# Normalising on ScalarE, division in token rows, and a new order of the front's passes

**Profile.** How to read it: one execution, slowest core, us unless ns; L and a number is a source line. 1 busy time by engine, 2 the same in 40 slices (tenths; PEclk the granted TensorE clock), 3 DMA queues, 4 the chain that set the end, 5 groups by cost and what they waited for, 6 DMA issues and landing times.

```text
span 1774.2 us, 32744 instructions
## 1 busy us (share of the span) xinstructions
PE 1429.4 (81%) x9906; PEld 1083.5 (61%) x9906; DVE 1026.7 (58%) x2701; ACT 831.9 (47%) x1417; POOL 692.0 (39%) x1275
## 2 busy tenths in 40 slices
PE   5999977527995368999999999999999884329991
PEld 4777765427995145666666666666666553319991
DVE  3676664331223655778777777887777774422224
ACT  3433322103553234667666666666666652105550
POOL 5887678863553122222211122222121001745551
PEclk9999998758998568999999999999999996559996
DMA  6600000006774301111111100111110000136774
GB/s 197 280 1 1 1 13 25 27 29 188 226 230 144 107 30 51 39 46 44 44 44 44 35 24 30 44 44 44 44 44 16 16 1 10 52 103 212 226 224 147
DMA packets 94846, 138.85 MB, mean 78 GB/s; under 512 B 13955, under 2 KB 71819, under 8 KB 92706
## 3 DMA queue, kind: packets, MB, share of 16 engines
q1 hardware_dynamic: 84050, 120.32, 21.5%
q0 software_dynamic: 9088, 16.88, 2.7%
q10 hardware_dynamic: 1616, 0.53, 0.1%
HBM read 88.71 MB, written 50.79 MB: 79 GB/s over the span
## 4 chain that ended last, share of the span: by engine, by line
PE 47%; DVE 6%; ACT 4%; issue 3%; DMA 3%; POOL 3%; SPq 0%; ACTq 0%; POOLq 0%; DVEq 0%
PE banks L1158 11%; PE banks L1173 11%; PE banks L1133 11%; PE banks L663 4%; PE banks L673 4%; POOL sorted L595 3%; ACT work L1268 3%; PE banks L1180 2%; DVE x L861 2%; PE banks L1139 2%; DVE m_rec L1394 1%; PE banks L1198 1%; DMA shared<-mixed 1%; DVE m_own L1394 1%; ACT q_rec L1263 1%
## 5 line engine op out<-in xcount | busy, mean ns | idle before, releaser
L1268 ACT ACTIVATE work<-banks 128x1024 f32<-128x1024 f32 x384 | 377.7, 1024 | 99.6 <-PE banks L1158 98.7
L1394 DVE TENSOR_REDUCE m_rec<-banks 128x2 fp32r<-128x512 f32 x512 | 335.0, 684 | 74.3 <-PE banks L1133 73.2
L1363 POOL TENSOR_SCALAR parts<-shared,headmask 96x256 fp32r<-96x256 f32 x256 | 117.5, 475 | 463.5 <-PE banks L1139 346.0
L706 ACT ACTIVATE work<-banks,work 128x256 f32<-128x256 f32 x312 | 147.7, 473 | 203.2 <-PE banks L663 203.2
L1133 PE MATMUL banks<-wide,q_rec 96*128 96x512 f32 x512 | 227.9, 453 | 5.3 <-DVE m_rec L1394 4.6
L602 POOL DMA_INDIRECT mixed<-shared,row_index x156 | 153.3, 983 | 168.2 <-DVE shared L836 140.6
L1394 DVE TENSOR_REDUCE m_own<-banks 128x2 fp32r<-128x512 f32 x256 | 170.0, 686 | 49.2 <-PE banks L1133 48.7
L673 PEld LDWEIGHTS banks<-work 128*128 128x128 f32 x1248 | 187.6, 192 | 15.8
L663 PE MATMUL banks<-xn,work 128*128 128x256 f32 x624 | 189.2, 388 | 0.0
L673 PE MATMUL banks<-work 128*128 128x128 f32 x1248 | 188.7, 275 | 0.0
L1158 PE MATMUL banks<-q_rec,wide 128*128 128x256 f32 x1024 | 176.7, 295 | 10.4 <-ACT q_rec L1263 6.5
(11 more groups left out here) (252 smaller groups left out, 2403.4 us busy)
## 6 DMA issues: line engine op xcount, KB each, us to landing
work<-in_experts SPq DMA_DIRECT2D x78, 578.0 KB, 4.0
sorted<-shared SPq DMA_DIRECT2D x16, 1032.0 KB, 17.0
xb<-sorted SPq DMA_DIRECT2D x78, 129.0 KB
shared<-mixed SPq DMA_DIRECT2D x16, 512.0 KB, 3.9
shared<-draft_k SPq DMA_DIRECT2D x48, 128.0 KB, 2.6
shared<-draft_q SPq DMA_DIRECT2D x48, 128.0 KB, 2.6
shared<-draft_rq SPq DMA_DIRECT2D x48, 128.0 KB, 2.6
draft_k<-splits SPq DMA_DIRECT2D x16, 256.0 KB, 2.0
```

The source lines that it names most:

```text
L706: nc.scalar.activation(b.h[:, n % 2, m, :], bank[:, m, 0:SLOTS], ACT.Gelu, bias=b.wb[:, n % DEPTH, 1024 + m:1025 + m]).then_inc(s["z_gelu" ...
L1268: nc.scalar.activation(b.p[:, k.slot("unit", P_SLOTS), :].rearrange("p (a n) -> p a n", a=2), bank[:, st:st + 2, :], ACT.Exp, scale=SCALE) ...
L1363: ins = nc.gpsimd.tensor_scalar(b.k_own[0:QK, 4 * g + h, :], b.k_parts[:, g, 0:SEQ], b.headmask[0:QK, h:h + 1], 1.0, ALU.mult, ALU.mult)
L1394: nc.vector.reduce_max(cols[:, t, at:at + 2 * step:step], src.rearrange("p (a n) -> p a n", a=2), AX.X).then_inc(s["s_free"], 1)
```

**Starting point.**

| what | value |
|---|---|
| median of three runs | 1776.5 us (1774.45 to 1776.52) |
| the profiled execution's own time, and its span | 1776.04 us, 1774.2 us |
| PE busy | 1429.4 us, 81% |
| DVE busy | 1026.7 us, 58% |
| ACT busy | 831.9 us, 47% |
| POOL busy | 692.0 us, 39% |
| POOL, second to ninth slice of 40 (44.4 us each) | 8 8 7 8 6 7 8 6 tenths |
| PEclk, the same slices | 9 9 9 9 8 7 5 8 tenths |

**Computes.**

```python
x = x + 0.5 * ffn(layernorm(x))                  # first net:  three layers of +-1 weights, 512-512-128
x = x + linear_attention(layernorm(x))           # 32 heads of 4 features
x = x + 0.5 * ffn(layernorm(x))                  # second net: the same weights
x = x + 0.5 * experts(layernorm(x))              # top 2 of 8 experts
x = x + attention(layernorm(x))
x = x + 0.5 * experts(layernorm(x))

def linear_attention(x):
    q, k, v = split(relu(x @ Wqkv.T))            # per head
    vk = einsum('bnhe,bnhd->bhed', pad_ones(v), k)
    o = einsum('bhed,bnhd->bnhe', vk, q)
    return (o[..., :4] / (o[..., 4:] + 1e-15)).reshape(B, N, C) @ Wp.T + bp
```

**Change tried.** Three things are done together. The normalising instructions move from GpSimd to ScalarE, as one activation with scale and bias on each tile; the statistics shrink from 13 to 8 GpSimd instructions on a chunk, with `bn_aggr` on VectorE. The linear attention's numerators and denominators are made with tokens in the partitions: a denominator stands once for each head (32 columns, in place of 128), and a transpose (`l_flip`, through ScalarE) turns the quotient for the projection. The passes' order is new: B chunks 0 and 1 run as passes 6 and 8, between the last A chunks, and `l_xn` and `g_rows` stand later in the list.

```diff
-A_AT = tuple(range(NCH))
-B_AT = tuple(range(NCH, 2 * NCH))
+A_AT = (0, 1, 2, 3, 4, 5, 7, 9)
+B_AT = (6, 8, 10, 11, 12, 13, 14, 15)
-STATS_OPS = 13
+STATS_OPS = 8
...
-        late = {14: ((1, 2), (1, 3), (1, 4)), 15: ((1, 5), (1, 5), (1, 5)), 13: ((2, 0), (2, 1), (2, 2))}
+        late = {14: ((1, 3), (1, 4), (2, 5)), 15: ((1, 5), (1, 5), (1, 5)), 13: ((2, 0), (2, 1), (2, 2))}
...
         yield "stat", CHUNK_OF[n], layer
-        yield ("l_xn" if layer == 1 else "g_rows"), CHUNK_OF[n], 0
+    def rows(n):
+        yield ("l_xn" if n in A_AT else "g_rows"), CHUNK_OF[n], 0
...
         yield "mid", n, 3
         yield from side(n, 3)
+        if 0 < n < PASSES - 1:
+            yield from rows(n - 1)
...
# front_tensor
-                    mm = pe.matmul(out[:, 256 * half:256 * half + 256], b.kv[:, t, 0:P], b.kv[:, t, P:3 * P],
+                    mm = pe.matmul(out[:, KVW * half:KVW * half + KVW], b.kv[:, t, 0:P], b.kv[:, t, P:P + KVW],
...
-            rhs = b.qT[:, SEQ * e:SEQ * e + SEQ]
-            pe.matmul(out[:, SEQ:2 * SEQ], b.kvm[:, e, P:2 * P], rhs, start=True, stop=True)
-            pe.matmul(out[:, 0:SEQ], b.kvm[:, e, 0:P], rhs, start=True, stop=True).then_inc(s["dve_full"], 1)
+            for j in range(2):
+                t = 2 * e + j
+                mm = pe.matmul(out[:, KVW * j:KVW * j + KVW], b.qT[:, P * t:P * t + P], b.kvm[:, e, :], start=True, stop=True)
+            mm.then_inc(s["dve_full"], 1)
+        elif what == "l_flip":
+            pe.wait_ge(s["dve_free"], DVE_TURN["l_num", c, 1] + 1)
+            for t in range(CT):
+                mm = pe.transpose(out[:, P * t:P * t + P], b.ratio[:, t, :], b.ident[:, :])
+            mm.then_inc(s["act_full"], 1)
...
# front_scalar
+    def normalised(out, t):
+        return nc.scalar.activation(out, b.x[:, t, :], ACT.Identity, bias=b.ln[:, 0, t:t + 1], scale=b.ln[:, 4, t:t + 1])
+    def stats_are_in(c, layer):
+        act.wait_ge(s["stat"], STATS_OPS * (STAT_TURN[c, layer] + 1))
...
+        if what == "xn":
+            stats_are_in(CHUNK_OF[c], 0 if c in A_AT else 2)
...
+            for j in range(CT):
+                ins = normalised(b.xn[:, j, :], CT * CHUNK_OF[c] + j)
+            ins.then_inc(s["xn_ready"], 1)
...
+        elif what == "g_rows":
+            stats_are_in(c, 3)
...
+            for j in range(CT):
+                t = CT * c + j
+                ins = nc.scalar.activation(b.xrow2[:, c % 2, j, :, 0:C], b.x[:, t:t + 1, :].to_broadcast([P, 2, C]),
+                                           ACT.Identity, bias=b.ln[:, 0, t:t + 1], scale=b.ln[:, 4, t:t + 1])
...
# front_gpsimd: stat has 8 instructions; the normalising ones are gone
-                nc.gpsimd.tensor_scalar(b.xrow2[:, c % 2, j, :, 0:C], b.x[:, t:t + 1, :].to_broadcast([P, 2, C]),
-                                        b.ln[:, 0, t:t + 1], b.ln[:, 4, t:t + 1], ALU.subtract, ALU.mult)
...
# front_vector
+            v.wait_ge(s["bn_part"], CT * (BN_TURN[c, e] + 1))
+            for t in range(CT * c, CT * c + CT):
+                nc.vector.bn_aggr(b.mv[:, t, :], b.bn[:, t, :]).then_inc(b.bn_done, 1)
...
-            nc.vector.reciprocal(b.den[:, half], b.den[:, half]).then_inc(s["inv"], 1)
+            nc.vector.reciprocal(b.den[:, e, :, :], b.den[:, e, :, :]).then_inc(s["inv"], 1)
```

More of the change, by code:

```diff
@@ L34 @@
 NE = 8
+LH = 32
+KVW = C + LH
 NH = 16
@@ L145 @@
 FRONT_SEMS = ["stat", "xn_ready", "xt_full", "x_hi", "x_split", "z_full", "z_hi", "z_split", "y_full", "y_copied",
-              "yt_full", "y_added", "l_xn", "biased", "act_full", "act_free", "dve_full", "dve_free", "den", "inv"]
+              "yt_full", "y_added", "l_xn", "biased", "bn_part", "tagged", "act_full", "act_free", "dve_full", "dve_free", "den", "inv"]
 FFN_XT, FFN_Y, ACT_BANK, DVE_BANK = 4, 5, 6, 7
-ACT_EVENTS = ("l_turn", "l_kv", "l_q", "g_turn")
+ACT_EVENTS = ("l_turn", "l_kv", "l_q", "l_flip", "g_turn")
 DVE_EVENTS = ("l_sum", "l_num", "l_proj", "g_lg", "g_rank")
-STATS_OPS = 13
+STATS_OPS = 8
 def front_order():
@@ L157, in front_order @@
         for step, slot, what, e in ((2, 0, "l_turn", 0), (2, 1, "l_kv", 0), (2, 2, "l_kv", 1), (2, 3, "l_q", 0),
-                                    (2, 4, "l_sum", 0), (3, 0, "l_num", 0), (3, 2, "l_num", 1), (3, 4, "l_proj", 0)):
+                                    (2, 4, "l_sum", 0), (3, 0, "l_num", 0), (3, 1, "l_num", 1), (3, 3, "l_flip", 0),
+                                    (3, 4, "l_proj", 0)):
             beside.setdefault((a + step, slot), []).append((what, c, e))
     for c, at in enumerate(B_AT):
-        late = {14: ((1, 2), (1, 3), (1, 4)), 15: ((1, 5), (1, 5), (1, 5)), 13: ((2, 0), (2, 1), (2, 2))}
+        late = {14: ((1, 3), (1, 4), (2, 5)), 15: ((1, 5), (1, 5), (1, 5)), 13: ((2, 0), (2, 1), (2, 2))}
         for (step, slot), what in zip(late.get(at, ((2, 0), (2, 2), (2, 4))), ("g_turn", "g_lg", "g_rank")):
@@ L202, in front_order @@
         yield from side(n, 2)
+        if n == PASSES - 1:
+            yield from rows(n - 1)
         if n + 1 < PASSES:
@@ L212, in front_order @@
     yield from turn_y(PASSES - 1)
+    yield from rows(PASSES - 1)
     yield from side(PASSES, 5)
@@ L300, in front_tensor @@
         elif what == "l_num":
-            pe.wait_ge(s["act_free"], ACT_TURN["l_q", c, 0] + 1)
-            rhs = b.qT[:, SEQ * e:SEQ * e + SEQ]
-            pe.matmul(out[:, SEQ:2 * SEQ], b.kvm[:, e, P:2 * P], rhs, start=True, stop=True)
-            pe.matmul(out[:, 0:SEQ], b.kvm[:, e, 0:P], rhs, start=True, stop=True).then_inc(s["dve_full"], 1)
+            if e == 0:
+                pe.wait_ge(s["act_free"], ACT_TURN["l_q", c, 0] + 1)
+            for j in range(2):
[7 more added lines that the diff above has]
+            mm.then_inc(s["act_full"], 1)
         elif what == "l_proj":
+            pe.wait_ge(s["act_free"], ACT_TURN["l_flip", c, 0] + 1)
             for t in range(CT):
-                mm = pe.matmul(out[:, P * t:P * t + P], b.ratio[:, P * t:P * t + P], b.wp0[:, :], start=True, stop=True)
+                mm = pe.matmul(out[:, P * t:P * t + P], b.ratioT[:, P * t:P * t + P], b.wp0[:, :], start=True, stop=True)
             mm.then_inc(s["dve_full"], 1)
@@ L340, in front_scalar @@
             src = bank[:, ACT_BANK, :]
-        if what == "turn_x":
+        if what == "xn":
+            stats_are_in(CHUNK_OF[c], 0 if c in A_AT else 2)
+            if c > 0:
+                act.wait_ge(s["xt_full"], c)
+            for j in range(CT):
+                ins = normalised(b.xn[:, j, :], CT * CHUNK_OF[c] + j)
+            ins.then_inc(s["xn_ready"], 1)
+            if c == 0:
+                act.wait_ge(b.loaded["ffn"], 16 * b.n_loads["ffn"])
+                act.wait_ge(b.signs, 5)
+                nc.scalar.activation(b.k1[:, :, :], b.k1u[:, :, :], ACT.Identity, bias=b.sc[:, 12:13],
+                                     scale=b.sc[:, 10:11]).then_inc(b.weights_ready, 1)
+        elif what == "l_xn":
+            stats_are_in(c, 1)
+            if c > 0:
+                act.wait_ge(s["act_full"], ACT_TURN["l_turn", c - 1, 0] + 1)
+            for j in range(CT):
+                ins = normalised(b.l_xn[:, j, :], CT * c + j)
+            ins.then_inc(s["l_xn"], 1)
+        elif what == "g_rows":
+            stats_are_in(c, 3)
+            if c == 0:
+                act.wait_ge(b.cleared, 16 * CLEARS)
+            if c > 1:
+                act.wait_ge(m[f"rows_{(c - 2) % RING}"], 128 * ((c - 2) // RING + 1))
+                act.wait_ge(s["act_full"], ACT_TURN["g_turn", c - 2, 0] + 1)
+            for j in range(CT):
+                t = CT * c + j
+                ins = nc.scalar.activation(b.xrow2[:, c % 2, j, :, 0:C], b.x[:, t:t + 1, :].to_broadcast([P, 2, C]),
+                                           ACT.Identity, bias=b.ln[:, 0, t:t + 1], scale=b.ln[:, 4, t:t + 1])
+            ins.then_inc(m["xn_ready"], 1)
+        elif what == "turn_x":
             act.wait_ge(s["xt_full"], c + 1)
@@ L360, in front_scalar @@
             nc.scalar.activation(b.qT[:, :], src, ACT.Relu).then_inc(s["act_free"], 1)
+        elif what == "l_flip":
+            nc.scalar.copy(b.ratioT[:, :], src).then_inc(s["act_free"], 1)
         elif what == "g_turn":
@@ L371, in stat @@
         tiles = slice(CT * c, CT * c + CT)
-        mean, diff, var, spare, r, t = (b.ln[:, k, tiles] for k in range(6))
-        even, odd = b.bn[:, tiles, 0:3], b.bn[:, tiles, 3:6]
+        shift, whole, minus, t, r = (b.ln[:, k, tiles] for k in range(5))
+        mean, var = b.mv[:, tiles, 0], b.mv[:, tiles, 1]
         pool.wait_ge(b.bn_done, CT * (BN_TURN[c, layer] + 1))
-        nc.gpsimd.tensor_tensor(mean, even[:, :, 1], odd[:, :, 1], ALU.add).then_inc(done, 1)
-        nc.gpsimd.tensor_tensor(diff, even[:, :, 1], odd[:, :, 1], ALU.subtract).then_inc(done, 1)
@@ L377, in stat @@
-        nc.gpsimd.tensor_tensor(var, even[:, :, 2], odd[:, :, 2], ALU.add).then_inc(done, 1)
+        nc.gpsimd.tensor_scalar(whole, var, LN_EPS, None, ALU.add).then_inc(done, 1)
```

(61 more changed lines are left out.)

**After the run.** New time over old: 1.0166, so slower.

The changed kernel takes 1803.45 us (median of four runs, 1801.98 to 1804.83), against 1775.47 us before (median of four): ratio 1.0166 with a 95% interval of 1.0137 to 1.0195, so slower, clear of the noise, though by less than 2%. The forecast was 1737 us, faster. The profiled execution took 1801.98 us, its span is 1799.8 us.

The account below looks back on a forecast made before the run. The prediction took TensorE to bound the front up to about 225 us and GpSimd behind that. Its terms, 27 + 8 + 8 - 4 = 39 us, came off 1776.5 to give 1737.5; it predicted 1737 us, from 1706 to 1762.

Parts of the forecast that it names:

- TensorE bounds the first net, GpSimd the second: Front: up to about 225 us TensorE busy 41.9 of 45 us; behind that GpSimd busy 34.1 of 40 us.
- Less work on GpSimd: Later front: a GpSimd chunk falls from 22 to 13 us, a pass to 16 to 17; five chunks save 27 us.
- the early second-net chunks: Two second-net chunks scatter where GpSimd gets idle, and linear attention fills TensorE in the passes they stretch: 8 us saved.
- the shorter tail: Last chunk's addition to last scatter's end, 35 us: about 5 waiting for older scatters and 3 of copies' excess go, 8 saved.
- ScalarE's wait for statistics: Mid-pass, ScalarE waits in order for statistics with TensorE's banks behind it: about 0.5 us in each of eight passes, 4 lost.
- the strongest way to a slower kernel: Each ScalarE wait for statistics, about 5 us, holds TensorE fully in all 16 passes: 80 us lost, about 1813 us; slower 0.04.
- ScalarE has room: Later front: ScalarE's part costs it less than 0.60 us for each tile, and it is busy 17 of 45 us.
- Narrower sums and added transposes about cancel: In passes bound by TensorE, narrower sums and the added transposes about cancel; no time counted.
- The new order helps: Setting two second-net chunks early uses GpSimd's idle time and fills TensorE with linear attention; counted as 8 us saved.

**Why the prediction was wrong.**

The main cause: the normalising was put into ScalarE's program order ahead of the evictions (the instructions that empty TensorE's banks) that TensorE waits for. With the same instructions on the same engine, only moved behind the four evictions of `first`, the kernel took 1736.4 us; as changed it took 1803.5, before 1775. So the place costs 67 us, and turns a gain of 2.2% into a loss of 1.7%. With the better place the forecast's 1737 us would have held, with 44.7 us gained where 43 were forecast and 6.0 lost up to pass 8 where 4 were. The pass numbers below are those of the front's 16 passes.

- *TensorE bounds the first net, GpSimd the second.* Right. In the kernel before, TensorE waited 39.9 us in 270 to 410 us for the rows that GpSimd normalised, and in the changed kernel 4.9 us for ScalarE's (below: engine, its line, whom it waited for, us in total, times, longest). The danger lay in the first half, where a wait of TensorE lengthens the pass.

```profile
PE banks L312 <- POOL shared L447: 39.9, 5, 15.8
...
PE banks L330 <- ACT shared L394: 4.9, 1, 4.9
```

- *Less work on GpSimd and the early second-net chunks bring 27 + 8 = 35 us in passes 9 to 15; the shorter tail, from the last chunk's addition to the last scatter's end, brings 8.* Right in size, as a sum: with the normalising moved behind the evictions, these passes took 129.3 us in place of 165.6 (36.3 gained) and the tail 26.4 in place of 34.8 (8.4). No run shows how the 36.3 divide between the two terms. In the changed kernel these passes still stalled, and took 143.0.
- *ScalarE's wait for statistics costs 0.5 us in each of eight passes, 4 us.* This is the step that failed, by its size. Up to the end of pass 8 the changed kernel lost 59.5 us, with passes of 21.1 us at 24.5 to 31.1; the better place brought 53.6 of them back, and the 6.0 left are near the 7.3 that the token rows alone, on the kernel before, lost up to there. The mechanism was named, as the strongest way to a slower kernel, with a chance of 0.04. That its 1813 us came within 10 of the measured time is partly luck: it charged 5 us to each of 16 passes, where the loss lies in passes 0 to 8 and passes 9 to 15 got shorter. Three things were left out of the 0.5 us. First, `bn`, aggregation and GpSimd's chain are one serial path that starts late: in the pass looked at, ScalarE stood still for 5.1 us with two banks behind it that TensorE had filled. The Trainium skill, "PSUM — Partial Sum Buffer", section "Engine vs sequencer instructions", calls ScalarE's queue strictly first in, first out; the trace agrees, with an eviction taken at 110.1 us whose matmuls had ended by 104.7. Second, TensorE lost not the gap alone: behind a gap of 6.1 us its granted clock was 0.63 on the mean of 8 us. Third, even without a wait the normalising's own 1.65 us stood ahead of evictions. With the first layernorm's statistics made a pass earlier the kernel took 1766.7 us, 37 us less: passes 0 to 2 fell by 26.4 us, but passes 3 to 7 by only 6.1, and these fell by 23.0 more with the new place. So in passes 3 to 7 most of the loss stayed without any wait for statistics, from the place alone: in a pass looked at, TensorE's gap was 3.1 us in place of 1.6, and six us at the half clock (0.50) followed.
- *ScalarE has room, 17 of 45 us busy.* True and beside the point: in the run with the better place it was busier than in the slow kernel, 44.2 against 33.5 of 85 us, and TensorE ran better.
- *Narrower sums and added transposes about cancel.* Not quite: the token rows alone made the kernel before slower by 0.27% (0.12 to 0.42%), about 5 us. TensorE's wait for VectorE's quotient between the two numerators (0.8 us) and for ScalarE's flip (0.7 us) came new into each pass of 21.1 us and made it 22.3.
- *The new order helps.* Yes, by 8 us in the changed kernel: with the order alone put back it took 1811.4. What the order is worth with the better place was not run.

What stays open: how the whole 67 us divide between TensorE's idle time and its lower clock. For one pass without a wait for statistics the rows give an estimate, 1.5 us of idle time and 3 us of clock in 4.5.

**What to carry to other kernels.**

When work moves to an engine with idle time, look at what stands behind its new place in that engine's list and who waits for that, not at the engine's busy share. Put work that waits for a long chain, or that nobody needs soon, behind the evictions of a bounding engine, into a gap that the trace already shows (here the 5.6 us in a pass that ScalarE waited for the output of `last` in the kernel before, at 95 to 180 us). A short gap on TensorE is to be priced with the slower matmuls behind it: here six us at half clock behind a gap of 3.1 us, and a full clock throughout the stretches whose longest gap was 1.6.

**What the runs showed of the hardware that was not expected.**

GpSimd's normalising depends on its form. As (x - mean) x r a tile of 128x128 took 0.79 to 0.80 us and one written twice (128x256) 1.22; as x r + shift, with the same operands from the same memory, 0.45 and 0.55 us. So about half of GpSimd's normalising load could have gone by rewriting two operations: with the normalising back on GpSimd in the new form, and all else as changed, the kernel took 1748.2 us, 55 less than as changed. No run took the form apart from the neighbouring engines' work, which differs between the kernels.
